# Exp and ln in place of tanh and reciprocal, with a new order, in an eight-core attention and mixture-of-experts kernel

## The chip, the cores and the metric

The kernel runs on the 8 cores of one Trainium2 chip. Each core takes one of the 8 batch rows: 1024 tokens of 128 features. The metric is the time of the slowest core in microseconds, as the device measures it, the median of several runs. A core has TensorE (PE, with its weight loads PEld), VectorE (DVE), ScalarE (ACT), GpSimd (POOL) and SyncE (SP), each working off its own list of instructions in order; semaphores order them against each other.

## The reference, cut to what matters

```python
x = x + 0.5 * ffn(layernorm(x))        # FFN 0
x = x + attention(layernorm(x))        # layer norm "L"
x = x + 0.5 * ffn(layernorm(x))        # FFN 1, the same weights

# ffn: 8 experts; comb holds a token's two best scores (others 0)
scores = xf @ gate_w + gate_b
h  = maximum(einsum('nd,edh->neh', xf, w1) + b1, 0)
eo = einsum('neh,ehd->ned', h, w2) + b2
out = einsum('ne,ned->nd', comb, eo)

# attention: token shift, then a scan over the 1024 tokens
x_sh = x shifted by one token
key, value = x*tmk + x_sh*(1-tmk), x*tmv + x_sh*(1-tmv)
receptance = sigmoid(x*tmr + x_sh*(1-tmr))
k, v, r = key @ Wk.T, value @ Wv.T, receptance @ Wr.T
q  = maximum(u + k_t, w)
e1, e2 = exp(-w - q), exp(u + k_t - q)
a, b = e1*a + e2*v_t, e1*b + e2
wkv_t = a / b
out = (wkv * r) @ Wo.T + bo
```

## The kernel before

The 1024 tokens of a core are four units of 256 tokens (two tiles of 128). Each unit goes through FFN 0, the attention and FFN 1. The eight experts are four pairs. A job number j stands for an FFN, a unit and a pair: j = 16f + 4u + p. `up.j` is a pair's first product on TensorE (each expert in three products of split float32, L853 to L857) into one of three Z banks, `relu.j` the activation on ScalarE (two instructions, L534), `down.j` the second product (L879) into one of two O banks, and `sum.j` weighs the four 128 by 128 results with the token's scores and adds them up on VectorE (L702, four instructions). For some of the 32 jobs ScalarE scales the four results instead (`wa.j`, L496), and GpSimd adds them (`fold.j`, `join.j`, L431, L445); there are eight such jobs, one of them in unit 1 and two each in units 2 and 3 of FFN 0, and one each in units 0, 1 and 2 of FFN 1.

A layer norm is `stat`, `mom` on VectorE, `rstd` on GpSimd (L410), and the scaled `norm` on VectorE (L623) or ScalarE (L512). `yT` turns the result on TensorE (L818), `hi` copies it to ScalarE's side as the rounded part (L519), and `lo` takes the rest on VectorE (L631). `score`, `sc`, `best`, `comb` make the experts' weights; `cs`, `cT`, `cC`, `bias`, `xb` bring in b2.

The attention of a unit is: `y2T` and `y2` (turned copy, L539), `diff` or `diffP` (VectorE or GpSimd) and `mix_k`, `mix_v`, `mix_r` (L717), `kv` (L895, L897) and `r` on TensorE, `dec` (four ScalarE instructions that make e1 and e2, L551 to L556), `scanB` and `scanA` (L742), `ev` (L733), the reciprocal of b in two halves `rcp0` and `rcp1` on VectorE (L750), `wkv` or `wkvP` (a times the reciprocal, on VectorE or on GpSimd, L463), `wkvr` (times r, L766), `o` (the product with Wo, L908), and `x2`, the sum with x. Sigmoid is computed as half of 1 + tanh of the half: `tanh` on ScalarE (L543), Wr halved by `wrh`, and the row sum of the halved Wr, a column made once by `rsum` and `rsumC`, added in `wkvr`. For the last unit, FFN 1 can begin only when its attention is done, and the sums of its four pairs end the program.

What every engine does next is written out by hand: a string `ORDER` names all steps, and each engine walks it and issues those that are its own. So a step's place in the string sets its place on its engine, while the waits for data are semaphores. SyncE issues most loads and the stores, ScalarE's queue issues the load of the packed vectors (`pack`), of x for unit 1 and of b2.

Of the kernel before, what the change touches and what calls it, by code (L numbers as in the profile page):

```python
# [35 lines left out]
ORDER = """
zero.1 zero.0 stat0.0 mom0.0 rstd0.0 vectors.0 gatew.0 norm0.0 w1hi.0 yT0.0 w1lo.0 hi0.0 lo0.0 up.0 w1hi.1 score0.0
relu.0 w1lo.1 stat0.1 up.1 w1hi.3 mom0.1 w1hi.2 neg0.1 w1lo.3 rstd0.1 relu.1 w1lo.2 up.3 sc0.0 best0.0 up.2 comb0.0
norm0.1 stat0.2 cs0.0 down.0 stat0.3 b2hi.0 mom0.3 relu.3 mom0.2 yT0.1 rstd0.3 wrh.0 cT0.0 b2lo.0 rsum.0 down.1
hi0.1 rsumC.0 neg0.2 cC0.0 lo0.1 relu.2 rstd0.2 norm0.3 bias0.0 up.6 xb0.0 sum.0 score0.1 relu.6 up.5 norm0.2 sc0.1  # L40
down.2 sum.1 relu.5 up.7 best0.1 sum.2 down.3 relu.7 comb0.1 up.4 sum.3 cs0.1 yT0.2 relu.4 down.5 x1b.0 statL.0
hi0.2 cT0.1 momL.0 down.4 lo0.2 cC0.1 rstdL.0 wa.5 up.10 normL.0 score0.2 relu.10 fold.5 up.8 sc0.2 join.5 best0.2
y2T.0 comb0.2 relu.8 bias0.1 down.6 cs0.2 xb0.1 y2.0 sum.4 up.9 up.11 relu.9 sum.6 down.8 relu.11 diff.0 down.7
mix_k.0 wa.8 mix_v.0 yT0.3 mix_r.0 kv.0 hi0.3 sum.7 fold.8 down.9 join.8 dec.0 statL.1 x1b.1 cT0.2 down.10 momL.1
negL.1 lo0.3 rstdL.1 wa.9 scanB.0 up.13 ev.0 tanh.0 rcp1.0 down.11 fold.9 cC0.2 relu.13 rcp0.0 join.9 bias0.2 up.14
normL.1 xb0.2 r.0 relu.14 scanA.0 up.12 sum.10 score0.3 relu.12 y2T.1 up.15 sc0.3 y2.1 wkv.0 down.12 diffP.1 best0.3
wkvr.0 relu.15 comb0.3 mix_k.1 o.0 cs0.3 wa.12 mix_v.1 sum.11 kv.1 fold.12 cT0.3 x2.0 down.13 dec.1 x1b.2 statL.2
stat1.0 join.12 down.14 momL.2 mom1.0 negL.2 neg1.0 cC0.3 mix_r.1 rstd1.0 wa.13 bias0.3 scanB.1 ev.1 tanh.1 down.15
# [902 lines left out]
```

## Time and profile before

| | us |
|---|---|
| median of 3 runs (lowest, highest) | 93.75 (92.93, 96.1) |
| the profiled execution | 93.16 |
| its span on the slowest core (5) | 91.3 |
| the spans of the eight cores | 88.6 to 91.3 |

| engine | busy us of the span | share |
|---|---|---|
| TensorE | 79.6 | 87% |
| VectorE | 74.6 | 82% |
| ScalarE | 56.5 | 62% |
| GpSimd | 38.4 | 42% |

The span runs from the first to the last instruction of a core; the execution's own time is that of the slowest core with what the device needs around it. A busy share is a mean over the program: its start waits for loads, in its middle all four units are in flight, and its end is the last unit alone. A granted clock of 1.00 is TensorE's 2.4 GHz level, 0.50 its 1.2 GHz level.

### The profile page before, as it was taken

The page shows a single profiled execution, that of the slowest core. Times are in us where ns is not written, and L with a number is a line of the kernel's source. Part 1 is how long each engine was busy: PE and PEld are TensorE (multiplying, and loading weights), DVE is VectorE, ACT ScalarE, POOL GpSimd, SP SyncE. Part 2 cuts the span into 40 slices and gives each one's busy share as a digit, 9 for nine tenths or more (in the row PEclk, how much of TensorE's full clock was granted, in tenths as well). Part 3 has the DMA queues.
Part 4 walks back from the last instruction along what each step waited for, and adds up shares of the span by engine and source line. Part 5 has one row for each costly group of instructions (what it writes and reads, how often), then busy time and mean ns, then how long its engine had stood idle before and what let it go on. Part 6 is the DMA issues. An engine that isn't in the chain of part 4 may idle for free.

```text
span 91.3 us, 2024 instructions; the slowest of 8 cores (88.6 to 91.3 us)
## 1 busy us (share of the span) xinstructions
PE 79.6 (87%) x582; PEld 73.7 (81%) x582; DVE 74.6 (82%) x296; ACT 56.5 (62%) x159; POOL 38.4 (42%) x90
## 2 busy tenths in 40 slices
...
DMA packets 3179, 2.62 MB, mean 29 GB/s; under 512 B 304, under 2 KB 2784, under 8 KB 3168
## 3 DMA queue, kind: packets, MB, share of 16 engines
q1 hardware_dynamic: 2688, 2.23, 7.9%
...
q8 instruction: 5, 0.08, 0.4%
q14 instruction: 6, 0.05, 0.2%
...
## 4 chain that ended last, share of the span: by engine, by line
DVE 30%; PE 29%; issue 15%; POOL 13%; ACT 5%; DMA 5%; DVEq 0%; POOLq 0%
DVE OUT L702 13%; PE O L879 9%; DMA pack<-packed 5%; PE Z L853 5%; PE Z L857 4%; PE Z L854 4%; POOL XA L445 3%; POOL fold L431 3%; PE TR L818 2%; POOL rstd_L L410 2%; DVE X L702 2%; DVE comb L666 2%; DVE XB L677 2%; POOL X1B L450 1%; ACT y_hi L519 1%
## 5 line engine op out<-in xcount | busy, mean ns | idle before, releaser
L879 PE MATMUL O<-w_f,H 128*128 128x128 f32 x252 | 34.3, 282 | 2.7 <-ACT S L496 1.5
L879 PEld LDWEIGHTS O<-w_f,H 128*128 128x128 f32 x252 | 31.3, 195 | 4.4 <-issue 4.3
L534 ACT ACTIVATE H<-Z,pack 128x256 f32<-128x256 f32 x64 | 26.4, 477 | 11.7 <-PE Z L857 11.7
L853 PE MATMUL Z<-y_hi,w_hi 128*128 128x256 f32 x64 | 20.8, 325 | 0.3 <-ACT y_hi L519 0.2
L857 PE MATMUL Z<-y_lo,w_hi 128*128 128x256 f32 x64 | 19.4, 303 | 0.0
L854 PE MATMUL Z<-y_hi,w_lo 128*128 128x256 f32 x64 | 18.8, 294 | 0.0
L853 PEld LDWEIGHTS Z<-y_hi,w_hi 128*128 128x128 f32 x64 | 13.1, 204 | 1.1 <-ACT y_hi L519 1.1
L857 PEld LDWEIGHTS Z<-y_lo,w_hi 128*128 128x128 f32 x64 | 13.1, 204 | 0.6 <-DVE y_lo L631 0.5
L854 PEld LDWEIGHTS Z<-y_hi,w_lo 128*128 128x128 f32 x64 | 13.1, 205 | 0.0
L702 DVE SCALAR_TENSOR_TENSOR OUT<-O,comb,OUT 128x128 f32<-128x128 f32 x42 | 12.6, 344 | 0.6
L702 DVE SCALAR_TENSOR_TENSOR X<-O,comb,X 128x128 f32<-128x128 f32 x36 | 10.2, 342 | 0.2
L496 ACT ACTIVATE S<-O,comb 128x128 f32<-128x128 f32 x32 | 9.1, 373 | 1.9 <-DVE comb L666 1.8
L423 POOL CAST comb_split<-comb 128x32 fp32r<-128x32 f32 x8 | 1.8, 226 | 16.6 <-DVE comb L666 16.6
L431 POOL TENSOR_TENSOR fold<-S 128x256 f32<-128x256 f32 x8 | 6.0, 750 | 5.7 <-ACT S L496 5.5
L519 ACT ACTIVATE y_hi<-TR 128x256 fp32r<-128x256 f32 x8 | 3.1, 384 | 7.0 <-PE TR L818 7.0
L750 DVE RECIPROCAL rcp<-B_ 128x128 f32<-128x128 f32 x8 | 7.2, 928 | 0.0
L410 POOL TENSOR_TENSOR rstd<-var_eps,minus_half 128x2 f32<-128x2 f32 x8 | 6.2, 774 | 0.7
L818 PE MATMUL TR<-ident,Y 128*128 128x128 f32 x16 | 3.3, 286 | 3.0 <-DVE Y L623 2.4
L800 PE MATMUL O<-ident 128*128 128x128 f32 x20 | 4.3, 382 | 1.7 <-POOL ident L394 1.6
L598 DVE BATCH_NORM_STATS2 st<-X 128x6 f32<-128x128 f32 x16 | 3.7, 280 | 2.2 <-DMA X<-x 2.2
L800 PEld LDWEIGHTS O<-ident 128*128 128x128 f32 x20 | 3.9, 287 | 1.9 <-POOL ident L394 1.6
L818 PEld LDWEIGHTS TR<-ident,Y 128*128 128x128 f32 x16 | 1.8, 140 | 4.0 <-DVE Y L623 2.8
...
## 6 DMA issues: line engine op xcount, KB each, us to landing
...
```

The lines of the kernel that those rows point to most:

```text
L410: nc.gpsimd.tensor_tensor(rstd[k][:, here(u)], var_eps[k][:, here(u)], minus_half[:], ALU.pow).then_inc(rstd_made[k], 1)
L431: nc.gpsimd.tensor_tensor(fold[:, n % S_RING], S[:, n % S_RING, 0:UNIT], S[:, n % S_RING, UNIT:2 * UNIT], ALU.add).then_inc(fold_made, 1)
L496: last = nc.scalar.activation(S[:, n % S_RING, at:at + P], o_bank(j)[:, at:at + P], ACT.Copy, scale=comb[f][:, u * TILES + c, e:e + 1])
L534: last = nc.scalar.activation(h_slot(j)[:, toks(k)], z_bank(j)[:, toks(k)], ACT.Relu, bias=b1_col[:, e:e + 1])
L702: nc.vector.scalar_tensor_tensor(out=dst[:, t], in0=out_bank(j, c)[:, k * UNIT + c * P:k * UNIT + (c + 1) * P], scalar=comb[f][:, t, e:e + ...
L750: nc.vector.reciprocal(rcp[:, n], B_[:, n]).then_inc(rcp_made, 1)
L800: nc.tensor.matmul(O[0][:, 0:P], ident[:], ident[:], start=True, stop=True)
L818: last = nc.tensor.transpose(TR[:, c * P:(c + 1) * P], Y[k][:, n], ident[:])
L853: nc.tensor.matmul(z, w1_hi[:, e], y_hi[f][:, toks(u)], start=True, stop=False)
L854: nc.tensor.matmul(z, w1_lo[:, e], y_hi[f][:, toks(u)], start=False, stop=False)
L857: last = nc.tensor.matmul(z, w1_hi[:, e], y_lo[f][:, toks(u)], start=False, stop=True)
L879: last = nc.tensor.matmul(out_bank(j, c)[:, at:at + P], h_slot(j)[:, at:at + P], w2_f[:, PAIR * p + k], start=True, stop=True)
```

## The change

Five things change.

1. Sigmoid is computed as exp(-ln(1 + exp(-x))): `sgE` (exp), `sgL` (ln with a bias of one), `sgX` (exp), three ScalarE instructions for `tanh`'s one. The halved Wr, its row sum and the steps `wrh`, `rsum`, `rsumC` go; `wkvr` multiplies only.
2. The reciprocal of b is computed as exp(-ln b) on ScalarE: `lnB` and `rcp`, each of 256 columns, for VectorE's two reciprocals of 128 columns.
3. The loads are split over SyncE's and ScalarE's queues by two lists; w2 is loaded in two halves.
4. TensorE first waits for the bank it will write, then issues 0 to 3 matmuls without a result into that bank (table `FILL`, nine in five places), then waits for its data.
5. `ORDER` is another. Scaled results are now listed by expert; it is the same eight jobs as before. `RSTD_ON_ACT` is empty, so its functions issue nothing.

```diff
+FILL = {'up.2': 2, 'yT1.0': 1, 'up.16': 3, 'down.19': 1, 'up.22': 2}
+SYNC_LOADS = ('x.0', 'w1.11', 'w1.23', 'w2.01', 'w2.23', 'x.3', 'att')
+ACT_LOADS = ('w1.00', 'pack', 'x.1', 'x.2', 'b2')
...
-SCALED = (((), (1,), (0, 1), (0, 1)), ((0,), (0,), (0,), ()))
+SCALED = (((), (2, 3), (0, 1, 2, 3), (0, 1, 2, 3)), ((0, 1), (0, 1), (0, 1), ()))
...
         def _(act):
+            load(act, ACT_LOADS[0])
             act.wait_ge(zeroed, 1)
             nc.scalar.activation(table_out[:], table_in[:], ACT.Exp)
-            act.dma_start(pack[:], packed).then_inc(pack_in, 16)
-            load(act, 1)
...
+            for what in ACT_LOADS[1:]:
+                load(act, what)
...
-            def receptance(u):
+            def sigmoid_exp(u):
+
                 act.wait_ge(mix_made["r"], nth("mix_r", u))
-                nc.scalar.activation(rec[:, toks(u)], mixed_in["r"][:, toks(u)], ACT.Tanh, scale=0.5).then_inc(rec_made, 1)
+                nc.scalar.activation(rec_log[:, toks(u)], mixed_in["r"][:, toks(u)], ACT.Exp, scale=-1.0).then_inc(rec_exp_made, 1)
+
+            def sigmoid_log(u):
+                if u == 0:
+                    act.wait_ge(columns_set, 2)
+                act.wait_ge(rec_exp_made, nth("sgE", u))
+                nc.scalar.activation(rec_log[:, toks(u)], rec_log[:, toks(u)], ACT.Ln, bias=one_col[:, 0:1]).then_inc(rec_log_made, 1)
+
+            def sigmoid(u):
+                act.wait_ge(rec_log_made, nth("sgL", u))
+                nc.scalar.activation(rec[:, toks(u)], rec_log[:, toks(u)], ACT.Exp, scale=-1.0).then_inc(rec_made, 1)
+
+            def denominator_log(u):
+
+                act.wait_ge(b_made, nth("scanB", u))
+                nc.scalar.activation(log_b[:, toks(u)], B_[:, toks(u)], ACT.Ln).then_inc(log_b_made, 1)
+
+            def reciprocal(u):
+                act.wait_ge(log_b_made, nth("lnB", u))
+                nc.scalar.activation(rcp[:, toks(u)], log_b[:, toks(u)], ACT.Exp, scale=-1.0).then_inc(rcp_made, 1)
...
-            def reciprocal(k):
-                def step(u):
-                    dve.wait_ge(b_made, nth("scanB", u))
-                    n = slice(u * UNIT + k * P, u * UNIT + (k + 1) * P)
-                    nc.vector.reciprocal(rcp[:, n], B_[:, n]).then_inc(rcp_made, 1)
-                return step
...
-                nc.vector.scalar_tensor_tensor(out=wkvr[:, toks(u)], in0=AT_K, scalar=r_half_sum[:, 0:1], in1=wkv[:, toks(u)],
-                                               op0=ALU.add, op1=ALU.mult).then_inc(wkvr_made, 1)
+                nc.vector.tensor_tensor(wkvr[:, toks(u)], AT_K, wkv[:, toks(u)], ALU.mult).then_inc(wkvr_made, 1)
...
+            def keep_busy(times, bank=O[0]):
...
+            def fill(name, i, bank):
+
+                keep_busy(FILL.get(f"{name}.{i}", 0), bank)
```

ScalarE's list at unit 0's attention, before: from the four `dec` instructions of unit 0 to the copy `yT` of unit 1 (L543 is the tanh, L496 a group `wa`, L534 pairs of relu).

```order
L551 ACTIVATE e<-AT,w_minus_u 128x256
L552 ACTIVATE e<-AT,u_minus_w 128x256
L554 ACTIVATE e<-e 128x256
L556 ACTIVATE e<-e,neg_2w 128x256
L496 ACTIVATE S<-O,comb 128x128 x4
L543 ACTIVATE mixed_r<-mixed_r 128x256
L525 ACTIVATE combT<-SM 128x128
L534 ACTIVATE H<-Z,pack 128x256 x2
L512 ACTIVATE Y_L<-X,shift_L,rstd_L 128x128 x2
L534 ACTIVATE H<-Z,pack 128x256 x4
L539 ACTIVATE yT<-TR 128x256
```

Tanh stands once, behind the group `wa`, and nothing else of the table's functions but the two exp. The same place in the changed program, from unit 0's `sgE` on (L596 is `sgE`, L602 `sgL`, L638 to L643 `dec`):

```order
L596 ACTIVATE rec_log<-mixed_r 128x256
L602 ACT_TABLE_LOAD
L602 ACTIVATE rec_log<-rec_log,one_col 128x256
L638 ACTIVATE e<-AT,w_minus_u 128x256
L639 ACTIVATE e<-AT,u_minus_w 128x256
L641 ACT_TABLE_LOAD
L641 ACTIVATE e<-e 128x256
L643 ACTIVATE e<-e,neg_2w 128x256
```

Here `sgE` and `sgL` have come ahead of `dec`, and two table loads with them. A little later, at unit 0's reciprocal (L606 is `sgX`, L611 `lnB`, L615 `rcp`):

```order
L606 ACTIVATE mixed_r<-rec_log 128x256
L611 ACT_TABLE_LOAD
L611 ACTIVATE log_b<-B_ 128x256
L586 ACTIVATE H<-Z,pack 128x256 x2
L615 ACT_TABLE_LOAD
L615 ACTIVATE rcp<-log_b 128x256
L591 ACTIVATE yT<-TR 128x256
```

The logarithm and the exp that take the reciprocal's place each have a load ahead. Rows ACT_TABLE_LOAD stand in the list where the functions alternate between exp and ln: the list of before has one such row, at its start; that of the changed program has 15, 14 of them from unit 0's `sgL` to unit 3's `rcp`.

VectorE's list around the last `wkvr` (unit 3's), before (L742 is `scanA`, L643 to L666 the scores of FFN 1's unit 2, L702 `sum.23`, L772 `x2`):

```order
L742 SCALAR_TENSOR_TENSOR A_<-e1,A_,ev 128x256
L643 SCALAR_TENSOR_TENSOR sc_part1<-SM,half_bias 128x16
L646 SCALAR_TENSOR_TENSOR sc1<-SM,sc_part1 128x2x8
L654 MAX best1<-sc1 128x8 x2
L666 MATCH_REPLACE comb1<-best1,sc1 128x10 x2
L766 SCALAR_TENSOR_TENSOR wkvr<-AT,r_half_sum,wkv 128x256
L702 SCALAR_TENSOR_TENSOR OUT<-O1,comb1,OUT 128x128 x4
L772 TENSOR_TENSOR X2<-TR,X1B 128x256
```

There unit 2's scores and the sums 21 and 22 are ahead of `wkvr.3`. In the changed program (L792 is `sum`, L732 to L743 scores, L844 `x2`):

```order
L766 TENSOR_TENSOR XB1<-SM,XA1 128x256
L839 TENSOR_TENSOR wkvr<-AT,wkv 128x256
L792 SCALAR_TENSOR_TENSOR OUT<-O1,comb1,XB1 128x128 x2
L792 SCALAR_TENSOR_TENSOR OUT<-O1,comb1,OUT 128x128 x2
L732 SCALAR_TENSOR_TENSOR sc_part1<-SM,half_bias 128x16
L735 SCALAR_TENSOR_TENSOR sc1<-SM,sc_part1 128x2x8
L792 SCALAR_TENSOR_TENSOR OUT<-O0,comb1,OUT 128x128 x4
L743 MAX best1<-sc1 128x8 x2
L844 TENSOR_TENSOR X2<-TR,X1B 128x256
```

The sums 21 and 22 and the scores of unit 2 now stand behind `wkvr.3`.

## Rows read from the trace of the kernel before

**Rows 1.** The page's first lines: span, busy us and share of each engine.

```profile
span 91.3 us, 2024 instructions; the slowest of 8 cores (88.6 to 91.3 us)
PE 79.6 (87%) x582; PEld 73.7 (81%) x582; DVE 74.6 (82%) x296; ACT 56.5 (62%) x159; POOL 38.4 (42%) x90
```

**Rows 2.** Span and mean granted clock of two cores.

```profile
core 1: 88.7 us, clock 1.000
...
core 5: 91.3 us, clock 0.955
```

**Rows 3.** Windows of core 5: length, each engine's busy us (instructions), clock, DMA.

```profile
2.00:31.10 29.10, 27.80 (x193) 26.75 (x193) 20.67 (x98) 16.95 (x50) 10.03 (x27) 0.88 0.25 68
31.10:71.30 40.20, 37.20 (x277) 33.45 (x276) 39.10 (x139) 31.24 (x91) 23.12 (x44) 1.00 0.02 4
71.30:91.30 20.00, 14.21 (x114) 13.09 (x114) 14.81 (x60) 6.99 (x21) 4.00 (x9) 0.96 0.08 22
```

**Rows 4.** Instruction groups: busy us, mean ns of one, idle before, releaser.

```profile
L534 ACT ACTIVATE H<-Z,pack 128x256 f32<-128x256 f32 x64 | 26.4, 477 | 11.7 <-PE Z L857 11.7
...
L512 ACT ACTIVATE Y<-X,shift,rstd 128x128 f32<-128x128 f32 x10 | 4.4, 487 | 0.8 <-POOL shift L415 0.8
...
L750 DVE RECIPROCAL rcp<-B_ 128x128 f32<-128x128 f32 x8 | 7.2, 928 | 0.0
```

**Rows 5.** Timeline of ScalarE, core 5, 32 to 36.6 us: start, us, instruction.

```profile
32.01 0.47 ACT L551 ACTIVATE e<-AT,w_minus_u 128x256 f32<-128x256 f32 x1 [0.54 <-PE AT L897]
32.38 0.47 ACT L552 ACTIVATE e<-AT,u_minus_w 128x256 f32<-128x256 f32 x1
32.74 0.42 ACT L554 ACTIVATE e<-e 128x256 f32<-128x256 f32 x1
33.05 0.50 ACT L556 ACTIVATE e<-e,neg_2w 128x256 f32<-128x256 f32 x1
33.45 1.14 ACT L496 ACTIVATE S<-O,comb 128x128 f32<-128x128 f32 x4
34.45 0.44 ACT L543 ACTIVATE mixed_r<-mixed_r 128x256 f32<-128x256 f32 x1
34.75 0.30 ACT L525 ACTIVATE combT<-SM 128x128 fp32r<-128x128 f32 x1
34.91 0.88 ACT L534 ACTIVATE H<-Z,pack 128x256 f32<-128x256 f32 x2
35.62 0.93 ACT L512 ACTIVATE Y_L<-X,shift_L,rstd_L 128x128 f32<-128x128 f32 x2
```

**Rows 6.** Timeline of ScalarE at the program's start.

```profile
0.72 1.28 ACT L476 ACT_TABLE_LOAD   x1 [0.72 <-PEq L943]
...
2.02 0.20 ACT L476 ACTIVATE table_out<-table_in 128x1 f32<-128x1 f32 x1
```

**Rows 7.** Timeline of VectorE, unit 0's mix for the receptance.

```profile
30.72 0.48 DVE L717 SCALAR_TENSOR_TENSOR mixed_r<-diff,pack,yT 128x256 f32<-128x256 f32 x1
```

**Rows 8.** Timeline of VectorE, 5 to 6.5 us.

```profile
5.39 0.16 DVE L580 TENSOR_TENSOR u_minus_w<-pack 128x1 f32<-128x1 f32 x1 [1.45 <-DMA pack<-packed]
...
5.88 0.60 DVE L623 TENSOR_SCALAR Y<-X,mv,rstd 128x128 f32<-128x128 f32 x2
```

**Rows 9.** Timeline of GpSimd, unit 3's quotient.

```profile
71.98 0.74 POOL L463 TENSOR_TENSOR wkv<-A_,rcp 128x256 f32<-128x256 f32 x1 [4.89 <-DVE A_ L742]
```

**Rows 10.** Timeline of VectorE, unit 2's scores and unit 3's wkvr.

```profile
71.75 0.15 DVE L643 SCALAR_TENSOR_TENSOR sc_part<-SM,half_bias 128x16 f32<-128x16 f32 x1
...
72.81 0.47 DVE L766 SCALAR_TENSOR_TENSOR wkvr<-AT,r_half_sum,wkv 128x256 f32<-128x256 f32 x1
```

**Rows 11.** The chain that ended last: start, us, engine; one of its sums.

```profile
85.48 1.14 DVE OUT L702 x4
```

**Rows 12.** Windows of core 6: as in Rows 3.

```profile
74.00:76.00 2.00, 0.53 (x5) 0.36 (x4) 2.00 (x8) 0.00 (x0) 0.24 (x1) 1.00 0.00 0
...
78.00:80.00 2.00, 2.00 (x11) 2.00 (x11) 1.75 (x11) 0.78 (x2) 0.43 (x2) 0.50 0.00 0
```

More of the change, by code:

```diff
@@ L34 @@
 NORM_ON_ACT = [('0', 1), ('0', 2), ('1', 0), ('1', 1), ('1', 2), ('L', 1), ('L', 2), ('L', 3)]
+RSTD_ON_ACT = []
 ORDER = """
[L37 to L45, printed above, removed]
@@ L51 @@
-sc1.0 relu.17 best1.0 stat1.1 down.16 dec.2 comb1.0 mom1.1 cs1.0 statL.3 down.17 neg1.1 mix_r.2 rstd1.1 momL.3 wa.16
-cT1.0 scanB.2 ev.2 norm1.1 rcp0.2 fold.16 down.18 cC1.0 join.16 negL.3 tanh.2 yT1.1 rcp1.2 bias1.0 r.2 hi1.1 rstdL.3
-lo1.1 up.22 xb1.0 scanA.2 up.20 normL.3 sum.17 wkvP.2 up.21 relu.20 wkvr.2 y2T.3 score1.1 sum.18 y2.3 down.20
-relu.21 diffP.3 sc1.1 relu.22 o.2 mix_k.3 best1.1 down.19 mix_v.3 comb1.1 x2.2 kv.3 cs1.1 wa.20 mix_r.3 stat1.2
-cT1.1 up.23 dec.3 mom1.2 fold.20 sum.19 down.21 join.20 neg1.2 store.0 cC1.1 scanB.3 rstd1.2 tanh.3 bias1.1 down.22
@@ new lines @@
+lo0.3 cT0.1 down.4 cC0.1 join.5 wa.8 bias0.1 cs0.2 up.11 xb0.1 fold.8 sum.4 down.6 relu.11 join.8 y2T.0 up.12 sum.6
+y2.0 down.9 relu.12 diff.0 mix_k.0 down.7 wa.9 mix_v.0 mix_r.0 kv.0 sum.7 sgE.0 fold.9 sgL.0 score0.3 dec.0 up.13
+x1b.1 statL.1 sc0.3 join.9 up.15 best0.3 comb0.3 relu.13 cT0.2 momL.1 down.12 negL.1 rstdL.1 scanB.0 relu.15 down.10
+ev.0 cC0.2 wa.12 scanA.0 cs0.3 bias0.2 up.14 xb0.2 normL.1 fold.12 sum.10 down.11 sgX.0 join.12 lnB.0 r.0 relu.14
+sum.11 y2T.1 down.13 rcp.0 y2.1 wkv.0 down.15 diffP.1 wkvr.0 wa.13 mix_v.1 o.0 mix_k.1 fold.13 x2.0 kv.1 stat1.0
@@ new lines @@
+join.13 cT0.3 mom1.0 down.14 dec.1 neg1.0 mix_r.1 rstd1.0 statL.2 momL.2 sgE.1 negL.2 ev.1 rstdL.2 cC0.3 scanB.1
+norm1.0 bias0.3 xb0.3 sgL.1 yT1.0 scanA.1 hi1.0 x1b.2 normL.2 lo1.0 sum.14 up.16 lnB.1 rcp.1 y2T.2 score1.0 sgX.1
+sum.15 wkvP.1 relu.16 up.17 y2.2 up.18 sc1.0 x1b.3 relu.17 statL.3 down.16 diffP.2 momL.3 relu.18 best1.0 comb1.0
+rstdL.3 mix_k.2 r.1 wa.16 mix_r.2 down.17 wkvr.1 negL.3 cs1.0 mix_v.2 sgE.2 o.1 normL.3 fold.16 cT1.0 kv.2 x2.1
+cC1.0 join.16 stat1.1 sgL.2 bias1.0 up.19 mom1.1 dec.2 xb1.0 rstd1.1 neg1.1 sum.17 y2T.3 down.18 relu.19 ev.2
@@ new lines @@
+scanB.2 y2.3 down.19 norm1.1 scanA.2 sgX.2 diffP.3 sum.18 yT1.1 r.2 hi1.1 lnB.2 lo1.1 rcp.2 mix_r.3 up.22 wkvP.2
+sum.19 sgE.3 up.21 sgL.3 relu.22 wkvr.2 up.20 store.0 mix_k.3 relu.21 mix_v.3 o.2 kv.3 sgX.3 x2.2 relu.20 stat1.2
+score1.1 dec.3 mom1.2 down.20 rstd1.2 sc1.1 best1.1 comb1.1 down.21 neg1.2 ev.3 wa.20 cs1.1 scanB.3 up.23 scanA.3
+norm1.2 down.22 fold.20 lnB.3 yT1.2 rcp.3 cT1.1 join.20 r.3 hi1.2 cC1.1 lo1.2 relu.23 wkvP.3 bias1.1 up.24 xb1.1
+wkvr.3 score1.2 sum.21 relu.24 up.25 up.27 sc1.2 relu.25 sum.22 o.3 relu.27 down.23 best1.2 x2.3 comb1.2 down.24
@@ L104, in nth_of @@
         return [s for s in order if s[0] in names].index((name, i)) + 1
-    def halves_inverted(u):
-        return max(nth_of(("rcp0", "rcp1"), f"rcp{k}", u) for k in range(TILES))
     EMPTIES = {
@@ L347, in freed, with rstd_ready @@
             return EMPTIED_BY[by], nth(by, k)
+        def rstd_ready(k, u):
+            if (k, u) in RSTD_ON_ACT:
+                return rstd_act_made[k], nth(f"rsA{k}", u)
+            return rstd_made[k], [n for s, n in order if s == f"rstd{k}" and (k, n) not in RSTD_ON_ACT].index(u) + 1
         def normed(k, u):
```

234 lines of the change are left out of this document (138 added, 96 removed).

## The prediction

> **What bounds the kernel now.** I read the cores first, then busy shares, then the windows of three stretches, then the timelines of ScalarE and VectorE. The profiled execution took 93.16 us and the span of its slowest core is 91.3 us [rows 1], so 1.9 us lie around the span; the median of the three runs is 93.75, 0.6 above the profiled one. Core 5 is slowest; core 1 does the same in 88.7 us [rows 2]. What parts them is TensorE's clock: mean 0.955 against 1.000.
>
> No engine bounds everything. TensorE is busy 27.80 of the 29.10 us up to 31.1; in the 40.20 us from there to 71.3 (the attention scan of the four units, mixed with both FFNs) VectorE is busy 39.10, TensorE 37.20 and ScalarE 31.24; in the last 20.00 all have gaps [rows 3]. So in the middle VectorE is full and ScalarE has 40.20 - 31.24 = 9.0 us free. ScalarE waits elsewhere mostly for TensorE's up products (11.7 us over the whole program [rows 4]). A change that takes work from VectorE and gives ScalarE more than 9 us there moves the bound to ScalarE.
>
> **What the change takes away.** Eight reciprocals of 928 ns, 7.2 us of VectorE [rows 4], and two small steps, halving Wr and taking its row sum; the product r*wkv loses its added column. This is worth something only while VectorE bounds.
>
> **What it adds on ScalarE.** Sigmoid becomes exp, ln, exp (12 instructions for 4 tanh) and the reciprocal ln, exp (8 instructions of 256 columns): 16 more. Each costs the distance to the next start: exp 33.05 - 32.74 = 0.31 us, tanh 34.75 - 34.45 = 0.30 [rows 5], so 16 x 0.31 = 5.0 us.
>
> The dear part does not stand in the diff. The order of the changed program has 15 table loads on ScalarE where that of before has one: exp and ln alternate, and before nearly each such turn stands an ACT_TABLE_LOAD. The 14 new ones all lie between the exp of unit 0's sigmoid (sgE.0) and the last reciprocal (rcp.3). The trace has one load: it starts at 0.72, takes 1.28 us, and the next activation starts at 2.02, 0.02 us after its end [rows 6]. 14 x 1.28 = 18.0 us. A load must also let the instruction before it end, where two activations overlap by about 0.10 (32.01 + 0.47 = 32.48 against the next start 32.38 [rows 5]): 14 x 0.10 = 1.4. In all ScalarE gets 24.4 us more in a stretch with 9.0 us free.
>
> The row shows exp running behind its own load; no run here shows ln beside exp. The Trainium skill, page ScalarE: Activation LUTs, section Table sets: the hidden batching unit, says that one set holds both exp and ln, so that a kernel with both needs one load. By that rule the 18.0 us would be gone, and the time would be that of the second rival below; by the changed program's list of instructions, they stand.
>
> **The sum.** I follow ScalarE through the new order, as it is now the engine that is always behind.
>
> Start: sgE.0 waits for mix_r.0, which starts at 30.72 and takes 0.48 [rows 7], so 31.2. Ahead of it the new order puts one up product and one down product more on TensorE, and on the other side saves the wait for the packed vectors: VectorE runs their six small steps from 5.39, when the DMA lands, and norm0.0 behind them at 5.88 [rows 8]. I take 31.2, between 30.4 and 32.5.
>
> From sgE.0 to rcp.3 ScalarE has, by the spacing of starts in [rows 5]: 10 pairs of relu x 0.71 = 7.1; 4 groups of S x 1.00 = 4.0; 6 pairs of norms x 0.78 (an instruction of 487 ns [rows 4] less the overlap, twice) = 4.7; 5 copies x 0.27 = 1.4; 3 combT x 0.16 = 0.5; 4 decays x 1.44 = 5.8; 20 exp and ln x 0.31 = 6.2: 29.7. With the loads (18.0 + 1.4) 49.1 us.
>
> Waits of ScalarE inside it: at least 0, at most the 9.0 it has now. Most of today's are waits for TensorE's products, and those vanish when ScalarE is the late one. What stays are round trips, such as in unit 1: y2.1 copied, diffP.1 on GpSimd 0.6, two mixes 0.4 each, the key and value products about 1.1, against which only one S group of 1.0 stands on ScalarE ahead of dec.1: 1.4 us of waiting. I take 3.0 in all, nearer the lower end. So rcp.3 ends at 31.2 + 49.1 + 3.0 = 83.3.
>
> Behind it: y_hi of unit 2, its y_lo, xb1.1 and then wkvr.3 on VectorE; the multiplication on GpSimd (0.74 [rows 9]) runs beside them: 1.9 us to the end of wkvr.3, at 85.2. Before, wkvr.3 ends at 72.81 + 0.47 = 73.3 [rows 10], so the tail is 91.3 - 73.3 = 18.0 us. The new order puts two more sums behind wkvr.3 (21 and 22, 1.14 each [rows 11]) and unit 2's scores (71.75 to 72.81, 1.0 us, ahead of wkvr.3 before): 3.3 us more. VectorE is busy 14.81 of the last 20.00 [rows 3], of which about 2 are the last store, so some 3 are gaps in which part of it fits: step by step I get 19.4 (between 18.0 and 21.3). Sum of the span: 85.2 + 19.4 = 104.6; with 1.9 around it 106.5, and by the median's distance 107.
>
> The other edits cost nothing here. The nine filler matmuls are at 0.2 us each 1.8 us of TensorE, issued after the bank is free and ahead of the wait; TensorE has, in the new middle, about 31 us of work in 52. Their cover is that slack; without it 1.8 us. Loads over two queues: w1's first pair leaves on ScalarE's queue ahead of the table load; x.1 leaves third there, one issue later than now. VectorE waits today for x.0 and the packed vectors alone, so a later x.1 is at worst some tenths of the start's bound above.
>
> **The clock.** On core 6 TensorE was busy 0.53 of 2.00 us in 74 to 76, and in 78 to 80 its granted clock was 0.50, the 1.2 GHz level [rows 12]; that core has a span of 90.1 against core 1's 88.7. In the new middle TensorE has such poor stretches again and again (behind down.18, and between up.20 and the wait for unit 2's wkvr, some 2.6 us each). There slow products are mostly covered by ScalarE's lateness; in the tail they are not. Core 5's numbers already carry one such fall, so I add nothing, and 0 to 5 us for the range.
>
> **Rivals.**
> (1) The loads hide: 13 of the 14 carry no wait of their own, so each may run as soon as the instruction ahead of it is out, while the next one's input is on its way. It decides for no slowdown if the ScalarE work added fits what it has free: 24.4 against 9.0 us speaks against it. If it held, TensorE would bound the middle: 37.20 instead of 40.20, tail +1.4, start -0.5: -2.1, a time of 91 us. Chance 0.04.
> (2) The change does no table loads on the chip, exp and ln found in one set: ScalarE then has 31.24 + 5.0 = 36.2 us in the middle, VectorE 39.10 - 7.2 = 31.9, TensorE 37.20: 91 us too. For it: little but that the program before has only one load for exp, tanh, relu and copy; against: the program's list. Chance 0.03.
> (3) Each load stands until the engine is at rest, with more than 0.10 lost: by [rows 5] an activation takes up to 0.50 alone, so 14 x 0.4 = 5.6 us more, 112. Chance 0.08. The same page of the Trainium skill, section What ACT_TABLE_LOAD costs, gives 1283 ns for the load and about 1380 ns of drain for each switch: by that 14 x 1.38 = 19 us more, about 126. The row at 2.02 speaks against a drain behind the load; one ahead of it no row shows.
> (4) TensorE's clock falls through the middle and tail, and TensorE bounds too: 31 us of work at half speed is about the whole 52, so waits of ScalarE for it return, some 6 us: 113. Chance 0.10.
>
> **How the numbers follow.** Forecast (ScalarE bound by loads at about 1.38 each): chance 0.75, 107 us, with own bounds 101 (no waits, no overlap lost, early start, the short tail) and 112 (more waits, the long tail). (3) and (4) reach to 114. Range 101 to 114. A measurement of this kernel tells about 2% from no change, which is 91.9 to 95.6 us here. Slower: 0.75 + 0.08 + 0.10 = 0.93; (1) and (2), both at 91 with an error of 2, split into faster 0.05 and the same 0.02.
>
> **What the new profile would show.** ScalarE with 15 ACT_TABLE_LOAD of 1.28 us, busy about 56.5 + 5 + 18 = 79 us, and over 90% busy between sgE.0 and rcp.3; VectorE's busy time down by about 7.5 us and now waiting for ScalarE (rcp, y_hi); rcp.3 ending near 83; a tail of about 21 us behind it; granted clocks below 1.0 in the middle. I am wrong if ScalarE is busy less than 70 us, if the loads lie in waits, or if ScalarE waits over 6 us in the middle.

## The result and the profile after

The changed kernel takes 113.66 us (median of four runs, 113.47 to 114.07) against 94.31 for the kernel before on the same chip: 1.218 times as long, 95% interval 1.207 to 1.229. Ratios and intervals here leave out executions in a slower state (one die longer at a lower granted clock, or a time over 1.5% above the kernel's fastest), so they are not quite the quotients of the medians. Forecast were 107 us, with 101 to 114 as the range. The direction and its cause are as forecast; the size is not: +19.35 us where +13.25 was forecast.

The first lines of the page after, with the row of TensorE's granted clock in 40 slices:

```profile
span 111.9 us, 2075 instructions; the slowest of 8 cores (109.4 to 111.9 us)
PE 89.6 (80%) x598; PEld 84.0 (75%) x598; DVE 71.0 (63%) x286; ACT 80.6 (72%) x189; POOL 37.1 (33%) x91
PEclk9999999999999995999955899959985999999996
```

Against [rows 1] VectorE is busy 3.6 us less, ScalarE 24.1 us more. TensorE's 10.0 us more are mostly not new work: with the table loads gone and the clock at 1.00 the same matmuls take 82.7 us (the first experiment), so 6.9 of the 10.0 come with the lower clock, which now falls in several slices of the middle. Three of the eight cores (span, mean granted clock):

```profile
core 1: 109.5 us, clock 0.914
...
core 5: 109.4 us, clock 0.938
...
core 7: 111.9 us, clock 0.916
```

Each is 18 us or more longer than any core of before [rows 1, 2]; what parts them from each other is not the mean clock.

The windows of core 7, the slowest. They are cut at the start of unit 0's sigmoid `sgE.0`, 34.31, and at the end of the last reciprocal `rcp.3`, 89.90; columns as in [rows 3]:

```profile
2.00:34.30 32.30, 30.48 (x210) 29.14 (x210) 21.65 (x98) 19.67 (x56) 11.10 (x28) 1.00 0.23 62
34.30:89.90 55.60, 41.39 (x251) 38.08 (x249) 32.57 (x119) 50.58 (x108) 20.67 (x42) 0.85 0.01 3
89.90:109.90 20.00, 17.38 (x139) 16.40 (x139) 16.71 (x69) 9.53 (x27) 4.10 (x9) 1.00 0.05 14
```

In [rows 3] the middle of 40.20 us has VectorE full and ScalarE at 31.24. Now it is 55.60 us, with ScalarE busy 50.58 (91%) and VectorE 32.57. ScalarE bounds it.

The table loads, by the line before which they stand (groups of instructions: busy us, mean ns of one, idle before):

```profile
L602 ACT ACT_TABLE_LOAD x4 | 5.1, 1283 | 0.1
L615 ACT ACT_TABLE_LOAD x4 | 5.1, 1283 | 0.1
L611 ACT ACT_TABLE_LOAD x3 | 3.8, 1283 | 0.1
L641 ACT ACT_TABLE_LOAD x2 | 2.6, 1283 | 0.0
L606 ACT ACT_TABLE_LOAD x1 | 1.3, 1283 | 0.0
```

These are 14, each as long as the one in [rows 6]; the fifteenth is the one at the start. The timeline of ScalarE on core 7 shows what surrounds a load:

```profile
42.74 0.46 ACT L606 ACTIVATE mixed_r<-rec_log 128x256 f32<-128x256 f32 x1
43.22 1.28 ACT L611 ACT_TABLE_LOAD   x1
44.51 0.42 ACT L611 ACTIVATE log_b<-B_ 128x256 f32<-128x256 f32 x1
44.83 0.82 ACT L586 ACTIVATE H<-Z,pack 128x256 f32<-128x256 f32 x2
45.67 1.28 ACT L615 ACT_TABLE_LOAD   x1
46.97 0.42 ACT L615 ACTIVATE rcp<-log_b 128x256 f32<-128x256 f32 x1
```

A load starts 0.02 us behind the end of the instruction ahead of it, and the next starts 0.01 to 0.02 behind the load. Without a load `log_b` and the instruction behind it are 0.32 apart; with one, `mixed_r` and `log_b` are 1.77 apart, where 0.31 would be usual. So at this place a load takes some 1.45 us out of the row of starts. Where an instruction works on the result of the one ahead, there is no overlap to lose: unit 1's `log_b` and `rcp` are 0.43 apart without a load (the one-set kernel below, core 3) and 1.72 with one (core 4 of the run with the clock kept up), 1.29 more.

### The profile page after: what moved, and what is told of

Same layout as the page of the kernel before. It is cut to its first block, busy times and chain, and to the rows that moved or that the text cites. A ratio compares the mean times of both kernels' runs of the same rounds, so it can differ in the third digit from the quotient of the medians.

```text
span 111.9 us, 2075 instructions; the slowest of 8 cores (109.4 to 111.9 us)
## 1 busy us (share of the span) xinstructions
PE 89.6 (80%) x598; PEld 84.0 (75%) x598; DVE 71.0 (63%) x286; ACT 80.6 (72%) x189; POOL 37.1 (33%) x91
## 4 chain that ended last, share of the span: by engine, by line
DVE 25%; PE 23%; ACT 22%; issue 20%; POOL 4%; DMA 4%; DVEq 0%; ACTq 0%; POOLq 0%
DVE OUT L792 10%; PE O L961 9%; DVE X L792 4%; DMA X<-x 4%; ACT H L586 4%; ACT S L548 3%; PE Z L934 3%; ACT L611 2%; PE Z L938 2%; PE Z L935 2%; PE O L873 2%; ACT L615 2%; PE TR L896 2%; POOL rstd_L L457 1%; ACT y_hi L571 1%
## 5 line engine op out<-in xcount | busy, mean ns | idle before, releaser
L961 PE MATMUL O<-w_f,H 128*128 128x128 f32 x252 | 36.2, 294 | 6.4 <-ACT H L586 5.4
L961 PEld LDWEIGHTS O<-w_f,H 128*128 128x128 f32 x252 | 33.4, 208 | 8.0 <-issue 5.6
L586 ACT ACTIVATE H<-Z,pack 128x256 f32<-128x256 f32 x64 | 26.1, 473 | 12.0 <-PE Z L938 11.9
L934 PE MATMUL Z<-y_hi,w_hi 128*128 128x256 f32 x64 | 22.4, 349 | 1.0 <-ACT y_hi L571 1.0
L938 PE MATMUL Z<-y_lo,w_hi 128*128 128x256 f32 x64 | 20.2, 316 | 0.0
L935 PE MATMUL Z<-y_hi,w_lo 128*128 128x256 f32 x64 | 20.1, 315 | 0.0
L935 PEld LDWEIGHTS Z<-y_hi,w_lo 128*128 128x128 f32 x64 | 14.5, 227 | 0.0
L792 DVE SCALAR_TENSOR_TENSOR OUT<-O,comb,OUT 128x128 f32<-128x128 f32 x42 | 12.6, 344 | 0.7
L792 DVE SCALAR_TENSOR_TENSOR X<-O,comb,X 128x128 f32<-128x128 f32 x36 | 10.3, 343 | 2.1 <-PE O L961 1.4
L720 DVE TENSOR_TENSOR y_lo<-TR,y_hi 128x256 fp32r<-128x256 f32 x8 | 3.4, 420 | 7.8 <-ACT y_hi L571 7.8
L873 PE MATMUL O<-ident 128*128 128x128 f32 x22 | 5.8, 433 | 3.0 <-POOL ident L439 1.6
L946 PE MATMUL SM<-b_split,combT 128*128 128x256 f32 x8 | 2.9, 364 | 5.6 <-ACT combT L577 5.6
L946 PEld LDWEIGHTS SM<-b_split,combT 128*128 128x128 f32 x8 | 1.5, 189 | 6.3 <-issue 6.3
L521 POOL TENSOR_TENSOR wkv<-A_,rcp 128x256 f32<-128x256 f32 x3 | 2.2, 733 | 11.5 <-ACT rcp L615 11.5
```

The lines of the kernel that those rows point to most:

```text
L586: last = nc.scalar.activation(h_slot(j)[:, toks(k)], z_bank(j)[:, toks(k)], ACT.Relu, bias=b1_col[:, e:e + 1])
L792: nc.vector.scalar_tensor_tensor(out=dst[:, t], in0=out_bank(j, c)[:, k * UNIT + c * P:k * UNIT + (c + 1) * P], scalar=comb[f][:, t, e:e + ...
L873: nc.tensor.matmul(bank[:, 0:P], ident[:], ident[:], start=True, stop=True)
L934: nc.tensor.matmul(z, w1_hi[:, e], y_hi[f][:, toks(u)], start=True, stop=False)
L935: nc.tensor.matmul(z, w1_lo[:, e], y_hi[f][:, toks(u)], start=False, stop=False)
L938: last = nc.tensor.matmul(z, w1_hi[:, e], y_lo[f][:, toks(u)], start=False, stop=True)
```

## The experiments

All kernels compute the whole reference; fillers and loads of the set already in place change no value. Kernels of one chip share the runs of the kernel before; its medians were 93.47, 93.94, 93.08 and 93.71.

**One set for all functions.** The automatic placing takes one set for exp and another for ln. A set with both, loaded once by hand, removes the 14 loads and nothing else:

```diff
+            nc.scalar.preload_act_table_set("natural_log_exp_and_others")
             act.wait_ge(zeroed, 1)
```

> The changed kernel, in which one table set that holds exp, ln, relu, copy and identity is loaded once at the start, so the 14 later table loads are gone and nothing else. Theory (the loads make the slowdown): the middle from sgE.0 to rcp.3, 55.6 us in the changed kernel, loses 14 x 1.38 = 19.3 us or somewhat more, ScalarE is no longer late there, TensorE's clock in the middle returns to above 0.95: 92 to 95 us, a ratio to before of 0.98 to 1.01. Rival A (the new order or the 16 more activations are to blame as well): it stays over 98 us, with ScalarE over 90% busy in the middle. Rival B (the loads were partly hidden): it gains clearly less than 19.3 us, about 100 us.

Measured: 94.37 us (93.74 to 94.83) against 93.47, ratio 1.016 [1.002, 1.031]. So the 14 loads are 19.3 of the changed kernel's 113.66 us, and what is left is 0 to 3% longer than the kernel before. One window of core 3, from `sgE.0` to the end of `rcp.3`:

```profile
35.19:70.94 35.75, 33.60 (x249) 30.88 (x249) 31.47 (x119) 31.98 (x94) 21.34 (x42) 1.00 0.02 5
```

The same stretch is 19.85 us shorter than core 7's above, with 18.6 us less of ScalarE, and the clock is 1.00. No engine is full; TensorE is nearest to it (33.60 of 35.75). The Trainium skill, page ScalarE: Activation LUTs, section Table sets: the hidden batching unit, says that ln and exp together need one load; with the set chosen by hand this run agrees, and its 94.37 us stand 3 us above the 91 that the second rival worked out. The same page of the Trainium skill, section What ACT_TABLE_LOAD costs, gives 1283 ns, which the rows above agree with, and a drain of about 1380 ns for each switch. The rows show only the 0.02 us on either side and the lost overlap, 1.29 to 1.45 us in all at the two places above; for this kernel the rows decide.

**Seven loads, at two places.** Into the kernel with one set, loads of that set are put back: seven for the reciprocals (ahead of `lnB` of units 0, 2, 3 and of all `rcp`), or the other seven for the sigmoids and decays. A load of the set that is already in place takes 1283 ns as well, in these runs and in the next two.

```diff
+                if u in (0, 1, 2, 3):
+                    nc.scalar.preload_act_table_set("natural_log_exp_and_others")
                 nc.scalar.activation(rcp[:, toks(u)], log_b[:, toks(u)], ACT.Exp, scale=-1.0).then_inc(rcp_made, 1)
```

> The changed kernel with the one set, but the seven loads ahead of lnB and rcp (where the changed kernel has them: lnB of units 0, 2 and 3, rcp of all four) put back, as loads of the same set. The seven of the sigmoid and the decays stay out. Theory (each load costs the same wherever it stands, as ScalarE is late all through): half way between the one-set kernel and the changed one, 103 to 105 us if that one is at 93 to 95. Rival 1 (a load costs nothing until ScalarE's free time of some 9 us is used up): seven loads are 9.7 us, so about 1 us above the one-set kernel, and the cost comes with the last seven. Rival 2 (those on the path b, ln, exp, quotient cost more than the others): above 105.

Measured: 106.23 us (104.88 to 108.96), ratio 1.142 [1.122, 1.162].

> The changed kernel with the one set, and only the seven loads of the sigmoid and the decays put back (sgL of all units, the decays of units 0 and 2, sgX of unit 3). The seven of the reciprocal alone cost 11.9 us, 1.69 each. Theory A (the first loads cost more than the last ones, whichever they are, as TensorE's clock falls with the first): again 105 to 107 us. Theory B (a load on the path from b to the quotient costs more than one beside it): 101 to 103 us, so that both halves add up to the changed kernel's 19.3.

Measured: 105.96 us (105.03 to 107.06), ratio 1.126 [1.118, 1.134]. In the total it doesn't matter which seven: they cost 11.9 and 11.6 us, more than half of 19.3. From `sgE.0` to `rcp.3` it takes 44.0 us with the first seven where the clock is 1.00, which is 35.75 + 7 x 1.18; up to 45.1 where it is 0.92. The rest of the 11.9 us is not ScalarE's row of loads: on the slowest core, 3, the tail is also longer (24.5 us, at a granted clock of 0.85, against 22.0 with one set). The other seven cost the same in another way: the middle is 45.8 to 47.1 us, at clocks of 0.89 to 0.93 on all cores, and the tail 22.0 to 23.1.

**Twice as many loads.** To the 14, another 14 ahead of relu pairs 13 to 22 and four groups of S:

```diff
+                    if k == 0 and 13 <= j <= 22:
+                        nc.scalar.preload_act_table_set("natural_log_exp_and_others")
```

> The changed kernel's 14 loads by hand (of the one set) and 14 more, one ahead of each of the ten relu pairs 13 to 22 and of the four groups S 12, 13, 16 and 20, all in the middle. Theory (at full clock seven loads lengthened the middle from 35.75 to 44.0 us and fourteen to 53.1, 1.2 to 1.3 each; the rest is TensorE's clock): the middle gets 14 x 1.28 to 1.38 longer, 18 to 19.3 us, and TensorE's clock, already low, adds 0 to 3: 131 to 136 us. Rival (a load's price falls as they grow more, 1.69 each for seven and 1.38 for fourteen in the whole time, since they run in waits that others made): under 128 us.

Measured: 134.98 us (133.16 to 137.08), against 93.08. The second 14 cost 21.3 us over the changed kernel, the first 14 cost 19.3. The middle is 73.3 to 74.0 us at clocks of 0.77 to 0.79. The middles with 0, 7, 14 and 28 loads are 35.75, 44.0 to 47.1, 53.1 to 55.7 and 73.3 to 74.0 us: nearly the whole of every load reaches the end of the middle.

**The loads in the kernel before.** 14 loads of its own set are put ahead of tanh, the decays and two copies:

```diff
+                if u in (0, 1, 2, 3):
+                    nc.scalar.preload_act_table_set("exp_and_others")
                 nc.scalar.activation(rec[:, toks(u)], mixed_in["r"][:, toks(u)], ACT.Tanh, scale=0.5).then_inc(rec_made, 1)
```

> The kernel before, unchanged but for 14 table loads of the set that it already has: ahead of the first and the third instruction of each unit's decays (8), of each tanh (4) and of the turned copies of units 2 and 3 (2). Theory (the loads alone make the slowdown, and ScalarE's free time of 9.0 us in the middle covers some of it here, as the 5.0 us of new functions are absent): 31.2 + 19.3 = 50.5 us of ScalarE in 40.2, with 3 to 5 us of waits that stay, makes the middle 13 to 16 us longer: 106 to 110 us. Rival A (in the order of before the 9.0 us free are not to be had): 112 to 114 us. Rival B (loads hide in waits): below 104.

Measured: 115.12 us (113.82 to 115.54) against 93.08: 22.0 us more. That is even more than in the changed kernel, though ScalarE had 9.0 us free there [rows 3]; the theory that its idle time absorbs part of these loads falls. What ScalarE waited for most, on the slowest core 2 (us in total, times, longest):

```profile
ACT H L535 <- PE Z L866: 15.0, 15, 2.6
```

Its waits for TensorE's up products grew from 11.7 [rows 4] to 15.0 us, where I had counted on them to shrink. The timeline shows how a load stands against a wait here:

```profile
32.02 1.28 ACT L557 ACT_TABLE_LOAD   x1 [0.53 <-PE AT L906]
33.32 0.47 ACT L558 ACTIVATE e<-AT,w_minus_u 128x256 f32<-128x256 f32 x1
```

The load runs behind the wait for the key and value products, not inside it, and everything that waits for the decays gets 1.28 us later. That is the edit's doing: at all 14 places, as the lines above show for tanh, the load is written behind the wait for the semaphore, and ScalarE works its list off in order. No run has a load written ahead of such a wait, so whether it would hide there is not shown. The granted clock of this core is 0.880.

**The loads over two queues.** Once alone, in the kernel before:

```diff
+            act.dma_start(w1_f[:, 0:PAIR], w1[:, 0:PAIR]).then_inc(w1_in[0], 16)
             act.wait_ge(zeroed, 1)
...
             load(act, 1)
+            load(act, 2)
```

(and w2 in two halves on SP's queue, w1's first part gone from it)

> The kernel before with the changed kernel's load lists alone (w1's first pair first on ScalarE's queue ahead of the table load, x.1 and x.2 behind pack there, w2 in halves). Theory (x.0 shares the DMA engines with w1's first pair, so the first norm comes late): first statistics at 3.7 to 5.0 us instead of 2.9 to 3.2, time up 1 to 2 us, ratio 1.01 to 1.02. Rival (the start's loads are hidden behind the packed vectors, which norm0.0 waits for in the order of before): within 0.5 us, ratio 1.00.

Measured: 95.47 us against 93.47, ratio 1.031 [1.020, 1.043]. An edit that I had costed at nothing costs 2 to 4%. Not all of it need be x.0: in the order of before the first norm also stands behind the packed vectors, and their first step starts at 8.02 us on the slowest core, 5, against 5.39 [rows 8]. And once taken back in the changed kernel:

```diff
-SYNC_LOADS = ('x.0', 'w1.11', 'w1.23', 'w2.01', 'w2.23', 'x.3', 'att')
-ACT_LOADS = ('w1.00', 'pack', 'x.1', 'x.2', 'b2')
+SYNC_LOADS = ('x.0', 'w1.00', 'w1.11', 'w1.23', 'w2.03', 'x.2', 'x.3', 'att')
+ACT_LOADS = ('pack', 'x.1', 'b2')
```

> The changed kernel with the load lists of before, table loads kept. Theory: the start moves forward by what x.0 was late, sgE.0 starts 1 to 2 us earlier, and since ScalarE is late from there on, the whole of it reaches the end: 111.5 to 112.7 us, ratio about 1.19 to 1.21. Rival (what is lost at the start is lost to TensorE's work ahead of kv.0): no change, 113.7 us.

Measured: 112.32 us (110.78 to 113.06), ratio 1.204 [1.175, 1.234]. The median is 1.3 us below the changed kernel's, but the intervals overlap; what the lists do is read from the start of the trace. VectorE's first instruction in the changed kernel, core 7:

```profile
4.82 0.49 DVE L687 BATCH_NORM_STATS2 st<-X 128x6 f32<-128x128 f32 x2 [3.97 <-DMA X<-x]
...
7.55 0.16 DVE L669 TENSOR_TENSOR u_minus_w<-pack 128x1 f32<-128x1 f32 x1
```

It waits 3.97 us for x.0, against 2.20 before (start 3.06 there on core 5). With w1's first pair issued on ScalarE's queue at 0.72 us, beside x.0 on SyncE's at 0.73, the first tile, which nothing can start without, lands later: the first instruction is at 3.7 to 5.0 us over the cores, with the old lists at 3.0 to 3.5. That the two transfers get in each other's way is the likely reason, not a measured one. Three middles, `sgE.0` to the end of `rcp.3`, two of this kernel (cores 0 and 1) and one of the next experiment (core 4):

```profile
30.55:83.75 53.20, 37.00 (x251) 33.68 (x249) 32.43 (x119) 50.03 (x108) 20.67 (x42) 0.94 0.01 4
```

```profile
30.75:86.45 55.70, 41.44 (x250) 38.10 (x249) 32.58 (x119) 50.68 (x108) 20.70 (x42) 0.85 0.01 3
```

```profile
31.90:85.00 53.10, 45.13 (x351) 42.10 (x350) 32.52 (x119) 49.98 (x108) 20.75 (x42) 1.00 0.01 4
```

ScalarE's busy time is nearly the same in the three (49.98 to 50.68). With the clock at 0.85 the stretch is 2.5 us longer. Where it is 0.94 nothing is lost, so the fall there must lie in products that nobody waits for. Core 0's whole span is 105.7 us, 1.1 above the 104.6 of the sum.

**The loads kept, the clock kept up.** More fillers in TensorE's long waits (and ahead of three bias products):

```diff
-FILL = {'up.2': 2, 'yT1.0': 1, 'up.16': 3, 'down.19': 1, 'up.22': 2}
+FILL = {'up.2': 2, 'yT1.0': 1, 'up.16': 4, 'down.19': 9, 'up.22': 4, 'o.0': 4, 'kv.1': 3, 'o.2': 3, 'down.22': 10, 'r.0': 2, 'kv.3': 3}
+BIAS_FILL = {'bias0.2': 9, 'bias0.3': 4, 'bias1.1': 7}
```

> The changed kernel with all its table loads, and some 45 more matmuls without a result on TensorE where it waits longest in the middle (ahead of bias0.2, o.0, kv.1, bias0.3, down.19, o.2, down.22, kv.3, bias1.1). The clock in the middle was 0.85 on core 7, with 1.2 GHz stretches behind waits of 2.5 us. Theory (part of the 3.5 us by which the middle was longer than predicted is the clock's: products that ScalarE waits for took twice as long): clock in the middle above 0.93, 111.5 to 112.7 us. Rival (ScalarE is late anyhow, and slow products lie in its shadow): clock up, time unchanged within 0.5 us; or slower by what the fillers delay.

Measured: 113.16 us (112.58 to 115.14), ratio 1.204 [1.197, 1.212]. The mean clock is now 0.98 to 1.00 on all cores and the middle 53.1 to 54.0 instead of 55.6, so the clock is worth 2.5 us there. Yet the median fell by 0.5 only, which is within the noise: the tail went from 22.0 to 22.7 to 24.4 us, since some fillers then stand ahead of products that are waited for.

**Both.** The same fillers, and the old load lists, so that neither of the two missed terms is left:

> The changed kernel with all its table loads, with the load lists of before and with the fillers that keep TensorE's clock up in the middle: both of the conditions under which the forecast of 107 us was made. Theory (the forecast missed only these two and 0.7 us of tail): sgE.0 at 30.5 to 31.5 on cores whose early clock holds, a middle of 53.1 and a tail of 22 to 23.5: a span of 106 to 108 and 108 to 110 us. Rival (something else than load lists and clock makes the middle or start longer): 111 us or more.

Measured: 113.04 us (111.65 to 114.58), ratio 1.208 [1.192, 1.223]: missed. In the profiled run core 4 takes 106.3 us and core 7 106.6, but core 6 takes 111.1. The windows of core 6 and of core 4, from 6 to 14 us and from `sgE.0` to `rcp.3`:

```profile
6.00:14.00 8.00, 5.44 (x34) 4.93 (x34) 5.03 (x30) 4.44 (x12) 2.23 (x7) 0.85 0.55 160
33.98:87.95 53.97, 46.02 (x347) 43.05 (x347) 32.51 (x119) 50.00 (x108) 20.66 (x42) 0.97 0.01 4
```

```profile
6.00:14.00 8.00, 7.77 (x60) 7.29 (x59) 6.05 (x32) 6.49 (x18) 3.70 (x10) 1.00 0.42 146
30.48:83.57 53.09, 45.13 (x351) 42.09 (x349) 32.51 (x119) 49.98 (x108) 20.78 (x42) 1.00 0.01 4
```

Core 6 gets through 34 matmuls by 14 us where core 4 gets through 60, and its `sgE.0` starts 3.5 us later, on a middle that is 0.9 longer. Core 4 alone comes near the sum of the prediction (30.5 + 53.1 + 22.7 = 106.3 against 31.2 + 52.1 + 21.3 = 104.6). The measured time is that of the worst of eight cores, and in four of the five executions one core is at 111.0 us or above, wherever it is.

**More fillers at the start, the changed kernel's own lists.** Two more matmuls ahead of the first product, to see whether the length of TensorE's wait for x.0 decides who is caught:

```diff
-BUSY = {'ident': 5, 'x': 0, 'stats': 1, 'moments': 2, 'rstd': 1, 'turn': 1}
+BUSY = {'ident': 7, 'x': 0, 'stats': 1, 'moments': 2, 'rstd': 1, 'turn': 1}
```

> The changed kernel with two more matmuls without a result at its very start, where TensorE waited 0.2 to 1.5 us for the first statistics as x.0 came late. Theory (in the changed kernel matmuls of 256 columns are 0.21 us apart up to 14.4 us on core 7, as at 1.2 GHz, and 0.12 apart from 9.0 on core 1: that wait is why, and it costs the slowest cores some 2 us): all cores reach sgE.0 by 33.0 and the time is 112 to 113 us. Rival (what decides is not the length of that wait): sgE.0 still at 34 on some cores, 113.2 to 114.2 us.

Measured: 115.34 us (112.68 to 116.44), not faster than 113.66. `sgE.0` starts at 31.5 to 32.0 on five cores and at 33.4 to 34.4 on three, so the forecast for the time fell. The theory holds better than that. On six cores TensorE's wait for the first statistics is gone, and on all six the matmuls of 256 columns come to 0.12 us apart within 0.7 us of the first one. On the two where it still waits, cores 3 and 6 (0.49 and 1.07 us), they stay 0.21 apart past 14 and past 11 us. The third late core, 7, has 0.12 too, but waits 2.50 us for w1's third pair, which VectorE splits behind a wait of 2.65 us for x of unit 1. But the length of the wait doesn't decide: in the changed kernel core 1 waits 0.98 us and has 0.12 from 9.0 us on, and core 0 waits 0.64 and still has 0.21 at 14 us.

**Without fillers, without the new order, and the best version.** All with one set. First the fillers out of the kernel of the first experiment (`FILL = {}`):

> The one-set kernel without the nine filler matmuls. Prediction's step: they cost nothing, being covered by TensorE's waits: within 0.5 us of the one-set kernel's 94.4. Rival A: they cost 0.5 to 1.5 us where TensorE has no slack (the three ahead of up.2 and down.19): 93. Rival B: without them the clock falls on some core: 95 to 96, with a clock below 0.98.

Measured: 96.5 us (95.78 to 102.31), ratio 1.026 [1.017, 1.034], against 94.37 with them on another chip: about 2 us, which the totals alone don't settle, as the intervals overlap. The middle does: it is 35.75 on three cores with the clock at 1.00, as long as with the fillers, and 38.2 to 38.5 on four where it is 0.91. The fillers cost nothing and pay by the clock.

The old order (before's order with exp, ln, exp in place of tanh and the reciprocal), old lists, no fillers:

> The new functions alone: exp and ln with one table set in the order of before (sgE, sgL and sgX where tanh stood, lnB and rcp where rcp1 stood), the load lists of before and no fillers. Theory (the order was made for these functions and holds a part of what they give): slower than the 93.2 us of the one-set kernel with the new order and the old loads, 93.5 to 95 us, about as before, since VectorE gets back 7.2 us and ScalarE 5.0 more, but the steps do not stand where they would use it. Rival (the functions give all of it by themselves, the order nothing): 92 to 93 us.

Measured: 98.86 us (98.54 to 100.92) against 93.08, without an interval: missed. In the old order the new functions alone cost 5.8 us, though they take work from VectorE; against the next kernel, which has the new order and the fillers, it is 5.7 us, of which by my estimate from the run above the fillers account for about 2. On core 1, whose clock is 1.00, the trace shows what the place in the order does: unit 0's five new instructions stand in one row on ScalarE, 32.83 to 34.98 us, ahead of the copy `combT`, and VectorE waits 2.80 us for the bias product behind it. Over the program it waits 6.5 us for `y_hi` there, in the kernel before 0.4 on core 1.

One set, old load lists, new order and fillers:

> The changed kernel with one table set loaded once and the load lists of before: new functions, new order and fillers without the table loads and without the late x.0. Theory (the start's 1 to 2 us are the changed load lists' and reach the end here as in the two runs that showed them): 92.5 to 93.3 us, the same as before or up to 1% faster. Rival (with ScalarE no longer late the new order has slack at its start): 94.4, as the one-set kernel.

Measured: 93.2 us (91.93 to 94.41, six runs) against 93.94, ratio 0.988 [0.981, 0.995]. It is the one kernel whose whole interval lies below 1: 1.2% faster than the kernel before, less than the 2% that the prediction names. With four fillers more ahead of `up.1`:

```diff
+FILL = {'up.1': 4, 'up.2': 2, 'yT1.0': 1, 'up.16': 3, 'down.19': 1, 'up.22': 2}
```

> The fastest kernel so far (one set, load lists of before) with four more matmuls without a result ahead of up.1, where TensorE waited 1.11 us for w1lo.1 on the cores whose clock then fell to 0.50 between 9 and 12 us (spans 90.2 to 90.4 against 88.5). Theory: the clock stays at 1.00 on all cores and the slowest core's span is 89 to 89.5: 91.5 to 92.5 us, about 1% less than without. Rival (the fall is set by what lies ahead of 8 us, or four matmuls delay up.1 where there is no gap): 93.2 us or more.

Measured: 92.53 us (91.8 to 94.05, six runs) against 93.08, without an interval that would tell it from the one above. The mechanism came in part only: in the window of 10 to 12 us the granted clock is 0.50 on one core in place of four, and on that one, core 5, TensorE waits 1.83 us for w1's first pair, ahead of the new fillers; its span is 91.5 us, where 89 to 89.5 was expected of the slowest.

## Why the prediction was right in kind and wrong in size

**The bound.** Right. ScalarE takes the middle over at 91% busy (80.6 us in the program, forecast 79), VectorE's busy time falls by 3.6 us (forecast 7.5: the number was wrong, and nothing hung on it; the durations of its instructions, added one by one, fall by about 7, but they now overlap less), `y_lo` waits 7.8 us for ScalarE.

**The loads.** Right in kind: 14 of 1283 ns, none hidden. On cores at a clock of 1.00, of the kernel with one set and of the one with the clock kept up, ScalarE's part of the middle without its waits goes from 35.75 - 3.25 = 32.5 to 53.1 - 2.65 = 50.45: 17.95 us for 14 loads, which is 1.28 each, against 19.4 in the sum. The lost overlap shows at single places, and not in the total: where the instruction behind the load works on the result of the one ahead, there was none to lose.

**ScalarE's other work in the middle.** A term mis-sized. The step "10 pairs of relu x 0.71 ..." gave 29.7; it measured 32.5. Spacings read in one crowded stretch [rows 5] are the shortest ones; an exp or ln behind the instruction whose result it takes comes 0.43 to 0.52 us later and not 0.31 (core 3 of the one-set kernel). This term is 2.8 short, the loads 1.45 and the waits 0.35 too long (3.0 against 2.65): 52.1 forecast, 53.1 measured on a core with the clock up.

**The clock, costed at nothing.** This step failed. "I add nothing" held for no core: the middle is 55.6 to 55.7 on seven of eight cores and 54.5 on the eighth. The windows show it as [rows 12] had shown in small:

```profile
38.00:40.00 2.00, 0.72 (x7) 0.53 (x5) 0.49 (x1) 1.99 (x5) 0.74 (x4) 1.00 0.01 4
...
42.00:44.00 2.00, 2.00 (x11) 2.00 (x11) 1.26 (x5) 1.98 (x5) 1.46 (x2) 0.50 0.00 0
```

TensorE is busy 0.72 us of the first window while ScalarE is full; in the later one it has the 1.2 GHz level and is full itself, with ScalarE full as well. I had argued that ScalarE's lateness covers slow products. It covers them only where no round trip runs through them: ScalarE's waits between `sgE.0` and `rcp.3` are 4.5 us at 0.85 and 2.65 at 1.00, and its busy time is 50.7 against 50.0. This is rival (4) in part only: the clock fell and waits of ScalarE came back, 1.9 us of them where (4) had some 6; but (4) had TensorE bound as well, and TensorE is busy 41.39 of 55.60.

**The start, taken at 31.2.** This step failed too, in two ways. "The other edits cost nothing" missed the load lists: x.0 lands about 1 us later, on most cores the early matmuls are slow besides, and with the old lists `sgE.0` is at 30.4 to 31.2, the forecast value. But that agreement is partly luck. I read 30.72 for `mix_r.0` on core 5 [rows 7], where the granted clock of 6 to 14 us is 0.62; the seven other cores have that instruction at 28.0 to 28.6. The window of core 5 and the instruction on core 1:

```profile
6.00:14.00 8.00, 7.21 (x34) 6.87 (x35) 5.69 (x30) 4.95 (x14) 2.07 (x7) 0.62 0.50 158
```

```profile
28.06 0.48 DVE L717 SCALAR_TENSOR_TENSOR mixed_r<-diff,pack,yT 128x256 f32<-128x256 f32 x1
```

I took a disturbed core's start, which stood in for 2 us that the new order adds ahead of `sgE.0` on an undisturbed one. In the changed kernel `sgE.0` is at 31.9 to 32.0 on cores 1, 2 and 6 (spans 109.4 to 109.6) and at 34.1 to 34.3 on cores 0, 4 and 7 (111.7 to 111.9).

**The tail.** From the end of `rcp.3` 22.0 us, forecast 21.3: 1.8 to the end of `wkvr.3` (forecast 1.9) and 20.2 behind it (forecast 19.4). The time around the span is 1.83, forecast 1.9.

**The nine fillers.** "Cost nothing" is borne out, 35.75 with and without them where the clock is 1.00; that without them four of eight cores lose some 2.6 us to the clock in a middle without table loads, the prediction didn't have.

Sum of the miss, in the span: start +3.1, middle +3.5 (2.5 by the clock, 1.0 by the terms), tail +0.7, which is 111.9 - 104.6 = 7.3 us. Undoing the failed steps gave single cores of 105.7 to 106.6 us, but not a program of that time. A sum for one core is not a sum for the slowest of eight, when each is disturbed by chance. I had the spread of the cores of before in hand (88.6 to 91.3 [rows 1]) and took the slowest one's disturbance as given, without asking how often the new kernel would add another.

**Rivals.** (1) falls: the loads don't hide in the changed kernel, nor, written behind the waits, in the kernel before with its 9 us free. (2) is what the kernel does once the set is chosen by hand, but not as written. (3) falls by the 1.28 us for each load in the total. By its time the changed kernel lies where (3) and (4) do, by the mechanism of (3) not at all and by that of (4) in part.

**Still open.** Why some cores and not others have their first products slow. In the new order with the old lists none of the 32 cores of four profiled executions has them slow at a clock row of 1.00, but in the old order with the old lists four of 24 have. With the new lists and two more matmuls ahead, none of the six cores whose wait for the first statistics had gone has them slow. That the length of this wait isn't what decides among the others is shown, what does is not. Eight of the 32 cores have instead a granted clock of 0.50 for some microseconds between 8 and 14 us, and why these is as open. Nor is it settled how much of the 4.8 us between best and worst core, with both failed steps undone, is this.
